# Adding the causal mask of the cross-attention scores in two 64-row products per head instead of one 128-row product

### What is the reference?

```python
scores = jnp.einsum('bqhe,bkhe->bhqk', q, k) / ATTN_SCALE
causal = jnp.tril(jnp.ones((S, S), dtype=bool))
scores = jnp.where(causal[None, None, :, :], scores, -jnp.inf)
pattern = jax.nn.softmax(scores, axis=-1)
...
z = jnp.einsum('bhqk,bkhe->bqhe', pattern, v)
```

### What does the change do?

The identity and the mask are copied once, by eight small DMAs between parts of SBUF, into `identh` and `maskh`, where rows 0 to 63 and rows 64 to 127 each hold both halves of the original. For head j the mask is then added from the 64 rows that this head's scores use: one product with the first 64 rows of the mask (128 columns), and one with its last 64 rows, over 64 columns, since the other 64 columns hold zeros there. The products of the two heads alternate.

```diff
+        identh = sb("identh", [P, 2, P], BF16)
+        maskh = sb("maskh", [P, 2, P], BF16)
...
+            def load_mask_halves():
+
+                sp.wait_ge(consts, CONSTS)
+                for whole, half in ((identb, identh), (maskb, maskh)):
+                    for j in range(2):
+                        for c in range(2):
+                            sp.dma_start(half[64 * j:64 * j + 64, c, :], whole[64 * c:64 * c + 64, :]).then_inc(mask_in, 16)
+
...
             load_cross()
+            load_mask_halves()
             for g in range(KV1):
                 place_maxima(FIRST, g)
...
                     if n == 0:
                         earlier_stage_read(pe, at)
+                        pe.wait_ge(mask_in, 16 * 8)
...
                     for j in range(2):
+                        rows = slice(64 * j, 64 * j + HD2)
                         banks.append(scores(at, "S2", n, j))
-                        nc.tensor.matmul(banks[j][:, qt * P:w], identb[:], maskb[:], start=True, stop=False,
+                        nc.tensor.matmul(banks[j][:, qt * P:w], identh[rows, 0, :], maskh[rows, 0, :], start=True, stop=False,
+                                         skip_group_check=True)
+                    for j in range(2):
+                        rows = slice(64 * j, 64 * j + HD2)
+                        nc.tensor.matmul(banks[j][:, qt * P + 64:w], identh[rows, 1, :], maskh[rows, 1, 64:P], start=False, stop=False,
                                          skip_group_check=True)
```

More of the change, by code:

```diff
@@ L353, in build @@
         id_done = sem("id_done")
+        mask_in = sem("mask_in")
         v1_done = sem("v1_done")
```

### What did one profiled run look like?

One profiled execution on the slowest core, in us unless ns is written; L12 is line 12 of the kernel. 1 busy time (PEld: TensorE's weight loads), 2 busy tenths in 40 slices (PEclk: granted clock), 3 DMA queues, 4 the chain that ended last, 5 costly groups with the idle time before them and its releaser, 6 DMA issues.

```text
span 2262.5 us, 33619 instructions
## 1 busy us (share of the span) xinstructions
PE 1945.5 (86%) x10259; PEld 1109.1 (49%) x10259; DVE 1331.9 (59%) x3235; ACT 985.4 (44%) x2361; POOL 272.8 (12%) x257
## 2 busy tenths in 40 slices
PE   5999999989999999989899999899999989755550
PEld 2355545554555455554555455545555455434440
DVE  4457664766476646755576647664766467354334
ACT  1546344644465254625463446444562546212223
POOL 2010001000000001000100010000000000028885
PEclk8799999998999899989999999989998989879995
DMA  7202000200012000200020002000120000049987
GB/s 215 82 29 52 15 13 30 52 24 13 20 34 52 12 11 30 55 18 16 28 54 15 13 30 52 24 13 20 33 54 12 11 1 1 12 136 224 214 194 244
DMA packets 78267, 122.02 MB, mean 54 GB/s; under 512 B 12448, under 2 KB 50592, under 8 KB 77440
## 3 DMA queue, kind: packets, MB, share of 16 engines
q1 hardware_dynamic: 62256, 86.78, 13.6%
q0 software_dynamic: 15824, 32.94, 6.6%
HBM read 82.30 MB, written 37.13 MB: 53 GB/s over the span
## 4 chain that ended last, share of the span: by engine, by line
PE 70%; DMA 9%; DVE 7%; ACT 6%; issue 5%; POOL 2%; SPq 0%; DVEq 0%; ACTq 0%; POOLq 0%
PE G L788 33%; DMA sum<-xT,idx_add 7%; PE G L938 7%; PE T L930 7%; PE S L920 6%; PE T L853 5%; PE S L829 4%; PE S L843 4%; ACT pT L493 2%; DVE negmax L1293 2%; PE G L867 1%; PE G L861 1%; PE S L915 1%; ACT probs L1054 1%; ACT zT L1044 1%
## 5 line engine op out<-in xcount | busy, mean ns | idle before, releaser
L1293 DVE TENSOR_REDUCE negmax<-S 128x1 f32<-128x512 f32 x512 | 325.1, 684 | 150.3 <-PE S L829 143.2
L1097 ACT ACTIVATE pT<-S 128x512 f32<-128x512 f32 x512 | 274.1, 600 | 235.9 <-PE S L843 233.4
L1054 ACT ACTIVATE probs<-S,negmax 128x128 f32<-128x128 f32 (+3 forms) x512 | 266.2, 529 | 81.9 <-DVE negmax L1173 80.9
L1173 DVE TENSOR_REDUCE negmax<-S 128x2 f32<-128x256 f32 (+3 forms) x256 | 209.2, 820 | 65.3 <-PE S L920 65.3
L930 PE MATMUL T<-ident,probs 128*128 128x128 f32 x1280 | 192.4, 282 | 56.7 <-ACT pT L493 39.4
L493 ACT COPY pT<-T 128x512 f32<-128x512 f32 (+2 forms) x192 | 153.8, 801 | 166.4 <-PE T L930 165.3
L930 PEld LDWEIGHTS T<-ident,probs 128*128 128x128 f32 x1280 | 142.4, 142 | 138.0 <-issue 76.5
L920 PE MATMUL S<-k2s,parts 64*128 64x128 f32 (+3 forms) x1536 | 188.6, 351 | 0.0
L788 PE MATMUL G<-wo,zT 128*128 128x256 f32 x768 | 175.0, 385 | 10.9 <-DVE zT L1303 6.0
L1182 DVE TENSOR_SCALAR probs<-probs,rrow 128x128 f32<-128x128 f32 (+3 forms) x512 | 174.8, 384 | 9.1
L938 PE MATMUL G<-pT,v2s 128*64 128x512 f32 (+3 forms) x1024 | 161.3, 459 | 4.9 <-ACT pT L493 4.9
(11 more groups left out here) (164 smaller groups left out, 2609.3 us busy)
## 6 DMA issues: line engine op xcount, KB each, us to landing
zT<-fn_expert_gate_up_w_dram SPq DMA_DIRECT2D x64, 256.0 KB, 3.3
q_parts<-q1parts SPq DMA_DIRECT2D x32, 256.0 KB, 2.3
pT<-L_ffn_expert_down_w_dram SPq DMA_DIRECT2D x64, 128.0 KB, 3.7
k1st<-k_parts SPq DMA_DIRECT2D x48, 128.0 KB, 4.1
q1st<-q_parts SPq DMA_DIRECT2D x96, 64.0 KB, 4.5
parts<-q_parts SPq DMA_DIRECT2D x96, 64.0 KB, 2.2
token_table<-x2s POOLq DMA_DIRECT2D x8, 640.0 KB, 3.7
xT<-in_x_turned_dram SPq DMA_DIRECT2D x8, 512.0 KB, 4.1
```

What stands on the lines that cost most here:

```text
L1054: nc.scalar.activation(probs[:, n % 3, j, 0:w], s_slot(at, "S2", n)[:, j, 0:w], ACT.Exp, bias=negmax[:, n % 4, j:j + 1], accum_out=rowsum[ ...
L1097: nc.scalar.activation(p1[:, i // 2, 2 * (i % 2) + j, :], s_slot(at, "X", n)[:, j, :], ACT.Exp).then_inc(s_sem(at, "X", n, j), 1)
L1173: nc.vector.tensor_reduce(negmax[:, n % 4, :], s_slot(at, "S2", n)[:, :, 0:w], AX_X, ALU.max, negate=True).then_inc(nm_ready, 1)
L1293: nc.vector.tensor_reduce(negmax1[:, g % 2, j, i % 2, i // 2:i // 2 + 1], s_slot(at, "M", n)[:, j, :], AX_X, ALU.max, negate=True).then_in ...
```

### How fast was the old version?

| what | value |
|---|---|
| time, median of 3 runs | 2270.59 us (2266.5 to 2271.27) |
| the profiled execution's own time, its span | 2264.24 us, 2262.5 us |
| mean granted TensorE clock | 0.932 of full speed |
| busy share of the span: PE, PEld, DVE, ACT | 86%, 49%, 59%, 44% |
| chain that ended last: PE, DMA, DVE, ACT, issue | 70%, 9%, 7%, 6%, 5% |
| of that chain: score products L920, mask products L915 | 6%, 1% |
| PE busy in 100 us of cross-attention, 410 to 510 us | 93.13 us |
| granted clock there | 0.98 |

### What happened to the run time?

The edit saved 0.6% of the run time.

The changed kernel takes 2254.89 us (median of 7 runs, 2244.9 to 2256.04), the kernel before 2266.94 us in the same comparison (7 runs, 2258.25 to 2271.27). The ratio is 0.994, with a 95% interval of 0.9919 to 0.9961: the change makes the kernel about 12 us faster. The profiled execution took 2256.04 us, its span is 2254.3 us, against 2262.5 us.

A forecast was written before the change was run, and what follows sets the result against it. TensorE was taken to bound the stages where the change acts. The terms 17 - 10 - 6 + 2 = +3 us gave 2274 us, expected between 2254 and 2296 us.

The forecast's parts named there:

- the strongest way to the other side: Mask block: half products start as their columns allow, some 27 ns apiece, savings stay whole, 2257 us; faster by over 0.2%: 0.34.
- four mask products at 45 ns apiece: Mask step on TensorE: four products take 0.18 us, 0.06 to 0.07 us more per step, about +17 us over 256 steps.
- The gap moves ahead of the mask: Whole-array-to-halves change, now before the mask, exposes a bf16 load instead of fp32: 0.04 us less per step, -10 us.
- A switch falls away between neighbouring score parts: Where two score parts adjoin, 42 in all, a switch to whole array and back disappears, about 0.15 us each: -6 us.
- The eight copies: Eight DMAs ahead of placing the maxima, for which TensorE already waits 6.9 us in the first stage: about +2 us, once.
- TensorE bounds the stage: Cross-attention: TensorE busy 93.13 of 100 us, 70% of the wait chain, so mask gains or costs pass almost whole.

### Why was the prediction wrong?

The prediction expected 2274 us, 3 us over before, from four terms, with 2257 us named as the strongest way to the other side, for the case that the four half products hold the engine no longer than the two whole ones. The measured 2254.89 us is that other side, and by that mechanism: 95 ns a part against 110 ns.

**The main cause of the outcome.** The changed kernel is 12 us faster mainly because TensorE changes the shape of its array less often. It pays each time it changes between a product that uses all 128 rows and one on 64 rows: the gap in front of the first half-array product is 205 ns where it is 110 ns in front of a whole-array one. Before, the mask brought the array back to the whole shape in each of 256 score parts. Where the neighbour is a whole-array part the change only moved that price ahead of the mask. Where one score part follows another (43 times) a round trip fell away, and the interval to the first score product shrank by 211 ns in the median (from 484 to 274 ns, or from 422 to 212 ns); behind 21 parts whose products use 64 columns of the array it shrank by 121 ns. With the halves in just these 64 parts, and the eight copies issued later, the kernel took 2253.34 us, 12.9 us under before, of which some 4 us lie outside the cross-attention, about half of them going with a shift of the granted clock; with the halves in the other 192 parts 2260.99 us, 5.3 us under. Inside the cross-attention of the first seven passes, where the granted clock is full, the 64 parts gain 1.09 us a pass and the 192 parts 0.75 us; in those 192 the mask itself is 15 ns cheaper and the second pair of score products comes 22 ns sooner. And with no product changed, but the whole-array mask set between the half-array scores, it took 2314.72 us, 51 us over before. The Trainium skill, TensorEngine Tiling (Array Packing), Key Properties, says that changing the tiling mode drains the engine; the trace and the last of these runs agree that the change holds the engine up, by about 0.1 us each way, while no row shows what the engine does in that time.

**The step that failed: four mask products at 45 ns apiece, 0.18 us, +17 us.** It said that weight loading or issue, not columns, limits the products, because six 128-column score products start "56 ns apart". That was an average over starts that are not evenly spaced. They start in pairs, 3 ns apart within a pair and 110 ns from the second pair to the third, so two halves do cost the time of one. The two 128-column mask products start 3 ns apart, the 64-column pair 63 to 66 ns later, and the scores 28 ns after that pair's first: 95 ns from first mask product to first score product, about what the two whole-array ones held (55 ns apart) and far from 180 ns. The term should have been near -4 us, 256 x 0.015 us taken from 2 x 55 against 95 ns. This is a miss of 21 us and turned the sign. The Trainium skill, TensorE: Matmul & The Clock Gate, Part 3, gives about 4 ns between the starts of products on different rows; the 3 ns here agree.

**The gap moves ahead of the mask, -10 us.** The change from whole array to halves was to fall in front of the mask, where it exposes a bf16 load instead of an fp32 one, 0.04 us less a part. The gap moved as said, but in front of the mask it is as large as it was in front of the scores (95 ns added in both places). What was gained came one pair later: the second pair of scores starts 22 ns sooner behind the first, -5.4 us in all between the scores of a part. That fp32 weights no longer stand directly behind the change of shape is the likely reason, not a tested one. The term was twice too large.

**A switch falls away between neighbouring score parts, 42 times at 0.15 us, -6 us.** The mechanism held and was the larger part of the gain; it measured 0.21 us in the median of 43, with -7.4 us in the gaps, since in 7 of the 43 TensorE waits for data there and the interval grew by 0.12 us. The term left out the 21 parts behind products that use all rows but only 64 columns (probabilities by values, and a key projection), which are a shape of their own: -2.5 us.

**The eight copies, +2 us.** Right in place and nearly in size. The queue issues the first placing of maxima 3.0 us later, and TensorE's wait for it ends 1.5 us later. The scores begin 3.4 us later, but the other 1.9 us go with a granted clock of 1.2 GHz for longer behind that wait, and stayed when the copies were issued behind the placing; that kernel took 2250.36 us, 4.5 us less, with intervals that overlap.

**TensorE bounds the stage, so the gain passes almost whole to the end.** This held in the main. TensorE's own intervals shrank by 18.3 us, and the last score product came 12.3 us sooner after the first. Of the difference, about 2 us is waiting in the intervals behind the score parts, where TensorE comes to its next part before the data does, and 4.1 us lies in all other intervals. A part of that goes with the clock: between the cross-attention of one pass and that of the next the changed kernel is at 1.2 GHz for 23.9 us in each pass, the kernel before for 20.5 and 23.9 us in turns, and these stretches grew from 149.3 to 149.6 us in the mean, 2 us over seven passes. How the rest divides was not tested.

### What carries over to other kernels?

Count the changes between whole-array and part-array products in the order in which TensorE gets them, and give small helper products (a mask, a bias) the shape of their neighbours: a round trip cost 0.21 to 0.30 us here, the helper product 0.055 us. Before dividing a group's duration by its count, look at single starts: products on disjoint rows start in pairs, and an average hides it. A one-time copy is cheap in bytes but not in a queue that something waits for; issue it behind that.

### What did the runs show of the hardware?

- A change from whole-array to 64-row products adds 95 ns to the gap (110 to 205 ns), and the change back about as much (behind 128-column scores from 113 to 203 ns). Behind it the next pair comes late as well: with fp32 weights of 128 columns 165 ns instead of 110 ns, and 142 ns where bf16 products stand in between.
- Products on the two halves overtake each other. Issued as head 0 first, head 0 second, head 1 first, head 1 second, they started at 0, 66, 7 and 73 ns (medians of 256 parts). The Trainium skill, TensorE: Matmul & The Clock Gate, Part 3, has products start strictly in order; for products on different rows these starts differ, and the measurement decides.
- 128-row products on a 64-column slice count as a shape of their own: from such a product to the first score product the interval shrank by 121 ns when the mask went from the whole array to halves, against 15 ns behind whole-array products.
